# Gathering the first layer in halves of 256 nodes, with the start of a graph kernel written out anew

**Trace summary.** How to read it: one execution, slowest core, us unless ns; L and a number is a source line. 1 busy time by engine, 2 the same in 40 slices (tenths; PEclk the granted TensorE clock), 3 DMA queues, 4 the chain that set the end, 5 groups by cost and what they waited for, 6 DMA issues and landing times.

```text
span 1200.5 us, 17190 instructions
## 1 busy us (share of the span) xinstructions
PE 1094.3 (91%) x6498; PEld 666.6 (56%) x6498; DVE 1000.9 (83%) x1633; ACT 651.0 (54%) x815; POOL 131.2 (11%) x97
## 2 busy tenths in 40 slices
PE   0156899999999999989999999999999999999988
PEld 0122445545545555446666666666666666666677
DVE  6999879779775013989989989989989989989987
ACT  2442433344432212248767767767767767767676
POOL 0582022022021010000010010010010010010010
PEclk9778899999999999999999999999999999999999
DMA  9636646445444010210010010020010010010010
GB/s 224 202 109 185 187 135 187 131 142 184 146 141 140 1 53 27 62 36 28 27 54 27 28 55 29 25 62 27 22 59 27 28 54 27 28 53 28 1 37 19
DMA packets 81765, 91.04 MB, mean 76 GB/s; under 512 B 5393, under 2 KB 72210, under 8 KB 81682
## 3 DMA queue, kind: packets, MB, share of 16 engines
q1 hardware_dynamic: 81682, 89.94, 25.0%
HBM read 64.75 MB, written 25.17 MB: 75 GB/s over the span
## 4 chain that ended last, share of the span: by engine, by line
PE 83%; DVE 10%; DMA 3%; issue 2%; ACT 1%; SPq 0%; DVEq 0%
PE banks L1188 25%; PE banks L726 16%; PE banks L1203 9%; PE banks L1207 9%; PE banks L1205 9%; PE banks L740 5%; PE banks L752 5%; DVE small L391 3%; DMA h2t<-in_x 2%; PE banks L778 2%; PE banks L1175 2%; DVE small L1007 1%; DVE big L428 1%; PE banks L1221 1%; DVE big L995 1%
## 5 line engine op out<-in xcount | busy, mean ns | idle before, releaser
L1188 PE MATMUL banks<-small,h2t 128*128 128x512 f16 x1536 | 369.7, 380 | 5.7 <-DVE big L995 5.3
L1116 ACT ACTIVATE small<-small,exp_bias,exp_scale 128x512 f32<-128x512 f32 x256 | 206.3, 807 | 174.1 <-DVE small L1024 173.7
L1203 PE MATMUL banks<-v_hi,small 128*128 128x257 f16 x1024 | 280.4, 274 | 2.6 <-ACT rows_c L1139 2.6
L1207 PE MATMUL banks<-v_hi,small 128*128 128x257 f16 x1024 | 280.4, 274 | 0.0
L1205 PE MATMUL banks<-v_lo,small 128*128 128x256 f16 x1024 | 279.8, 273 | 0.0
L726 PE MATMUL banks<-big 128*128 128x512 fp8e3 x1024 | 243.0, 392 | 37.0 <-DVE big L428 37.0
L1188 PEld LDWEIGHTS banks<-small,h2t 128*128 128x128 f16 x1536 | 148.4, 98 | 151.2 <-DVE big L995 14.7
L726 PEld LDWEIGHTS banks<-big 128*128 128x128 f16 x1024 | 98.2, 97 | 167.4 <-issue 42.2
L995 DVE SCALAR_TENSOR_TENSOR big<-adj_pair,banks 128x512 f32<-128x512 uint8 x242 | 165.4, 684 | 27.3 <-PE banks L1188 17.0
L1038 DVE TENSOR_TENSOR small<-small 128x512 f16<-128x512 f32 x256 | 181.4, 709 | 2.5 <-ACT small L1124 1.9
L1024 DVE TENSOR_TENSOR small<-big,banks 128x512 f32<-128x512 f32 x242 | 163.6, 679 | 4.1 <-PE banks L1221 4.0
(11 more groups left out here) (124 smaller groups left out, 819.4 us busy)
## 6 DMA issues: line engine op xcount, KB each, us to landing
small<-rows_scratch SPq DMA_DIRECT2D x128, 128.0 KB, 3.1
adj_pair<-in_adj SPq DMA_DIRECT2D x64, 256.0 KB, 2.8
adj_pair<-in_adj SPq DMA_DIRECT2D x16, 512.0 KB, 5.0
rows_scratch<-adj_pair SPq DMA_DIRECT2D x16, 512.0 KB, 2.9
h2t<-in_x SPq DMA_DIRECT2D x8, 512.0 KB, 15.4
small<-in_adj SPq DMA_DIRECT2D x8, 512.0 KB, 5.5
v_lo<-in_adj SPq DMA_DIRECT2D x8, 512.0 KB, 4.4
rows_scratch<-small SPq DMA_DIRECT2D x8, 512.0 KB, 2.9
```

Of the source, the lines that this page charges most:

```text
L1116: nc.scalar.activation(p_32[:, slot, :], p_32[:, slot, :], ACT.Exp, bias=exp_bias[:, :], scale=exp_scale[:, :])\
L1188: last = nc.tensor.matmul(qk_ps[k % QK_RING][:, :], h2t[:, h, s, k * P:(k + 1) * P], t_q[c % 2][:, h, u, :], start=(n == 0), stop=(n == 5))
L1203: nc.tensor.matmul(pv_ps[t][:, 0:D + 1], p_hi[:, slot, q], v_hi[:, k, 0:D + 1], start=(k == 0), stop=False)
L1207: last = nc.tensor.matmul(pv_ps[t][:, 0:D + 1], p_lo[:, slot, q], v_hi[:, k, 0:D + 1], start=False, stop=(k == KT - 1))
```

**Starting point.**

- time, median of 3: 1200.54 us
- the profiled execution's own time: 1202.58 us
- its span: 1200.5 us
- TensorE matmul busy: 1094.3 us (91%)
- VectorE busy: 1000.9 us (83%)
- ScalarE busy: 651.0 us (54%)
- GpSimd busy: 131.2 us (11%)
- mean granted TensorE clock: 0.976

**Reference program.**

```python
# x: 4096 x 256 f32; adj: 4096 x 4096 bool, symmetric, diagonal set, about 32 ones a row
def _L0_gnn_ref(x, real_edge_mask, fake_edge_mask, W1, b1, W2, b2):
    _, idx = jax.lax.top_k(fake_edge_mask.astype(jnp.float32), 16)   # the first 16 neighbours
    res = jnp.sum(x[idx], axis=1) / 16
    return jax.nn.relu((x + res) @ W1 + b1) @ W2 + b2
def _L1_gnn_ref(neuron_states, adjacency, Wq, Wk, Wv):
    q, k, v = (neuron_states @ W.T for W in (Wq, Wk, Wv))
    mask = adjacency.T
    attn = softmax(jnp.where(mask, q @ k.T, -1e30), axis=1)
    return jnp.where(mask, attn, 0.0) @ v
h = jnp.maximum(_layernorm(x), 0.0)
x = x + _L0_gnn_ref(h, adj, adj, W1, b1, W2, b2)
h = jnp.maximum(_layernorm(x), 0.0)
x = x + _L1_gnn_ref(h, adj, Wq, Wk, Wv)
```

**Patch.**

- x is loaded in quarters, and its statistics and normalization run by halves (16 of 32 tiles each).
- The gather of every chunk (`HALF_CHUNKS = 8`) goes in two halves of 256 columns; the first needs only the chunk's first two transposed tiles, and there are twice as many products of half the width.
- The f16 rounding of the normalized x goes from GpSimd to ScalarE (`h_high`).
- For tiles 0, 1 and 3 to 8 the cut's operand is made on VectorE (`over_on_vector`); the scan starts from -16, so the bias drops out.
- The TensorE steps of the scales go from chunk 0's gather into chunk 1's; the first MLP no longer waits for the scales. Some buffers move for that, and half of a column of ones is set later.
- The loops that interleave the engines' work are replaced by lists.

The diff, cut to its core:

```diff
+HALF_CHUNKS = 8
+HC = CH // 2
+EARLY_TILES = [0, 1, 3, 4, 5, 6, 7, 8]
...
         load_nat(0)
+        load_x(0)
+        load_x(1)
         load_nat(1)
...
+        load_x(2)
+        load_x(3)
+        load_nat(2)
+        step(0)
         load_nat(3)
+        step(1)
...
-            nc.gpsimd.tensor_copy(h_j[:, k, 0, :], x_all[:, k, :]).then_inc(h_hi_done, 1)
...
+        def over_on_vector(n):
+
+            nc.vector.tensor_scalar(cum[:, n % 2, :].bitcast(BF16), cum[:, n % 2, :], 0.0, 256.0, ALU.max, ALU.mult)\
+                .then_inc(over_early, 1)
...
+        ln1_stats(0)
+        ln1_stats(1)
+        ln1_var(0)
         scan(1)
+        cut_rows(0)
         fill(1)
-        cut_rows(0)
-        ln1.begin(0)
-        ln1_stats(0)
+        ln1_scale(0)
+        over_on_vector(1)
         cut_rows(1)
-        ln1_var(ln1_stats(1))
         scan(2)
-        ln1_scale()
+        ln1_stats(2)
         fill(2)
+        transpose_rows(0)
+        ln1_stats(3)
+        ln1_var(1)
         scan(3)
-        transpose_rows(0)
+        ln1_scale(1)
         cut_rows(2)
+        transpose_rows(1)
         fill(3)
-        transpose_rows(1)
+        over_on_vector(3)
         cut_rows(3)
         scan(4)
         fill(4)
+        over_on_vector(4)
         transpose_rows(2)
         scan(5)
+        cut_rows(4)
+        transpose_rows(3)
         fill(5)
-        transpose_rows(3)
-        cut_rows(4)
+        over_on_vector(5)
         scan(6)
+        setup_max()
+        cut_rows(5)
         fill(6)
-        setup_max()
-        step(5)
-        step(6)
+        over_on_vector(6)
+        transpose_rows(4)
+        cut_rows(6)
+        scan(7)
+        fill(7)
+        over_on_vector(7)
+        transpose_rows(5)
+        scan(8)
+        cut_rows(7)
+        transpose_rows(6)
+        fill(8)
+        over_on_vector(8)
+        scan(9)
+        cut_rows(8)
+        fill(9)
+        add_rows(0)
+        transpose_rows(7)
+        ln2_scale(0)
+        scan(10)
         setup_scale()
-        step(7)
+        cut_rows(9)
         setup_split()
...
+        def h_high(w):
+            act.wait_ge(h_relu, 4 * (w + 1))
+            nc.scalar.activation(h_j[:, 4 * w:4 * (w + 1), 0, :], x_all[:, 4 * w:4 * (w + 1), :], ACT.Copy)\
+                .then_inc(h_hi_done, 1)
...
+            if c < HALF_CHUNKS:
+                half, w = k // 2 // NW, k // 2 % NW
+                if w == 0:
+                    pe.wait_ge(transposed, TC * c + TC // 2 * (half + 1))
+                if c == 0 and half == 0:
+                    pe.wait_ge(h_lo_done, w + 1)
+                at = slice(half * HC, (half + 1) * HC)
+                tiles = [(4 * w + b, w, b) for b in (k % 2 * 2, k % 2 * 2 + 1)]
...
+            for j, w, b in tiles:
+                for h in range(DH):
+                    for s in range(2):
+                        last = nc.tensor.matmul(res_ps[c % 2][:, h, at], h_j[:, j, s, h * P:(h + 1) * P],
+                                                adj_t[c % 2][:, w, at, b].bitcast(F8),
+                                                start=(j == 0 and s == 0), stop=(j == KT - 1 and s == 1))
...
+        gather(0, 0, 32)
+        mlp_up(0, 0)
+        mlp_up(0, 1)
+        mlp_up(0, 2)
+        gather(1, 0, 1)
+        mlp_up(0, 3)
+        gather(1, 1, 6)
+        mlp_down(0)
+        gather(1, 6, 17)
+        largest()
+        gather(1, 17, 20)
+        spread_scales()
+        gather(1, 20, 21)
+        transpose_h2(0, 0)
...
```

More of the change, by code:

```diff
@@ L208, in layer0, with half_of @@
     var1, std1, inv1, rs1 = part(8, 1)[:, :, 0], part(9, 1)[:, :, 0], part(10, 2), part(12, 2)
-    wq_sb, wk_sb, wv_sb, a_f = (act_t[:, i, :].rearrange("p (h d) -> p h d", h=DH) for i in range(4))
+    def half_of(half):
+        return slice(KT // 2 * half, KT // 2 * (half + 1))
+    late_v = v_hi[:, KT // 2:KT, :].rearrange("p k m -> p (k m)").bitcast(F32)
+    wq_sb, wk_sb, wv_sb, a_f = (late_v[:, i * DH * D:(i + 1) * DH * D].rearrange("p (h d) -> p h d", h=DH)
+                                for i in range(4))
     b2_sb = hid_t[0:1, 0, 0:D]
@@ L222, in layer0 @@
     wvt_ps = mem.banks[:, 3, :].rearrange("p (h d) -> p h d", h=DH)
-    m_ps = mem.banks[:, 4, 0:2 * P + 2]
+    m_ps = mem.banks[:, 6, 0:2 * P + 2]
     b2_ps = mem.banks[:, 5, 0:D]
     w_loaded = sem("mlp_weights_loaded")
-    x_loaded = [sem(f"x_loaded{i}") for i in range(2)]
+    x_loaded = [sem(f"x_loaded{i}") for i in range(4)]
+    ones_set = mem.ones_set
+    bias_loaded = sem("bias_loaded")
     qkv_loaded, shared_consts, zeroed = sem("qkv_loaded"), sem("shared_consts"), sem("zeroed")
@@ L250, in layer0, with scalar_overs @@
     MOVED = 16 * GR
+    def scalar_overs(n):
+        return sum(i not in EARLY_TILES for i in range(n + 1))
     def rows(t, c):
@@ L431, in transpose_rows, with ln1_stats @@
             last.then_inc(transposed, 1)
-        def ln1_stats(half):
-            dve.wait_ge(x_loaded[half], 16 * GR)
-            for k in range(16 * half, 16 * (half + 1)):
+        def ln1_stats(quarter):
+            dve.wait_ge(x_loaded[quarter], 16 * GR)
+            for k in range(8 * quarter, 8 * (quarter + 1)):
                 last = nc.vector.bn_stats(stats1[:, k, :], x_all[:, k, :])
[L437 to L452, removed]
+            if quarter % 2 == 1:
+                last.then_inc(ln1_counted, 1)
+        def ln1_var(half):
+            k = half_of(half)
+            ln1.begin(half)
+            dve.wait_ge(ln1_counted, half + 1)
+            nc.vector.tensor_tensor(sum1[:, k], stats1[:, k, 1], stats1[:, k, 4], ALU.add)
+            nc.vector.tensor_tensor(dev1[:, k], stats1[:, k, 2], stats1[:, k, 5], ALU.add)
+            ln1.then(nc.vector.tensor_tensor(dif1[:, k], stats1[:, k, 1], stats1[:, k, 4], ALU.subtract))
+            ln1.then(nc.vector.tensor_tensor(dif1[:, k], dif1[:, k], dif1[:, k], ALU.mult))
+            ln1.then(nc.vector.scalar_tensor_tensor(dev1[:, k], dev1[:, k], 4.0 / D, dif1[:, k], ALU.mult, ALU.add))
+            nc.vector.tensor_scalar(var1[:, k], dev1[:, k], 0.25, EPS, ALU.mult, ALU.add).then_inc(ln_ready, 1)
@@ L453, in ln1_scale @@
+        def ln1_scale(half):
+            k = half_of(half)
+            dve.wait_ge(std1_done, half + 1)
+            scale_of(ln1, std1[:, k], inv1[:, k, :], var1[:, k], rs1[:, k, :])
+            nc.vector.scalar_tensor_tensor(rs1[:, k, 1], sum1[:, k], -0.5, rs1[:, k, 0], ALU.mult, ALU.mult)\
                 .then_inc(h_scaled, 1)
@@ L530, in setup_split @@
             setup.end()
[L532 to L540, removed]
+        dve.wait_ge(consts, 1)
         scan(0)
@@ L574, in vector @@
+        scan(8)
[10 more added lines that the diff above has]
+        scan(10)
         setup_scale()
-        step(7)
+        cut_rows(9)
         setup_split()
[L577 to L595, removed]
+        transpose_rows(8)
@@ new lines, in vector @@
+        fill(10)
+        scan(11)
+        cut_rows(10)
+        transpose_rows(9)
+        fill(11)
+        scan(12)
+        value_low(0, 0, v_ps[0])
+        value_low(0, 1, v_ps[1])
+        cut_rows(11)
+        fill(12)
+        scan(13)
+        transpose_rows(10)
+        cut_rows(12)
+        fill(13)
+        scan(14)
+        add_rows(1)
+        transpose_rows(11)
+        ln2_scale(1)
+        cut_rows(13)
+        transpose_rows(12)
+        fill(14)
+        scan(15)
+        cut_rows(14)
@@ new lines, in vector @@
+        fill(15)
+        scan(16)
+        value_low(1, 0, v_ps[0])
+        value_low(1, 1, v_ps[1])
+        transpose_rows(13)
+        cut_rows(15)
+        fill(16)
+        scan(17)
+        transpose_rows(14)
+        cut_rows(16)
+        fill(17)
+        scan(18)
+        transpose_rows(15)
+        cut_rows(17)
+        fill(18)
+        scan(19)
+        add_rows(2)
+        transpose_rows(16)
+        ln2_scale(2)
+        cut_rows(18)
+        transpose_rows(17)
+        fill(19)
@@ new lines, in vector @@
+        scan(20)
+        cut_rows(19)
+        fill(20)
+        scan(21)
+        value_low(2, 0, v_ps[0])
+        value_low(2, 1, v_ps[1])
+        transpose_rows(18)
+        cut_rows(20)
+        fill(21)
+        scan(22)
+        transpose_rows(19)
+        cut_rows(21)
+        fill(22)
+        scan(23)
+        transpose_rows(20)
+        cut_rows(22)
+        fill(23)
+        scan(24)
+        add_rows(3)
+        transpose_rows(21)
+        ln2_scale(3)
+        cut_rows(23)
+        transpose_rows(22)
@@ new lines, in vector @@
+        fill(24)
+        scan(25)
+        cut_rows(24)
+        fill(25)
+        scan(26)
+        value_low(3, 0, v_ps[0])
+        value_low(3, 1, v_ps[1])
+        transpose_rows(23)
+        cut_rows(25)
+        fill(26)
+        scan(27)
+        transpose_rows(24)
+        cut_rows(26)
+        fill(27)
+        scan(28)
+        transpose_rows(25)
+        cut_rows(27)
+        fill(28)
+        scan(29)
+        add_rows(4)
+        transpose_rows(26)
+        ln2_scale(4)
```

(308 more changed lines are left out.)

112 lines of the change are left out of this document (44 added, 68 removed).

**Effect.** New time over old: 0.975, so faster.

The changed kernel takes 1170.46 us, the median of four runs (1168.98 to 1172.81), beside 1200.44 us for the kernel before: 0.975 of its time, 95% interval 0.9731 to 0.9769, or 30.0 us less.

A forecast was written before the change was run, and what follows sets the result against it. It took TensorE to bound the kernel from 150 us on, starved before. 28.5 us earlier, less 3 for the halves and 1.5 for a late tile, gave 24 us, so 1176.5 us, range 1166 to 1190.

The forecast's parts named there:

- TensorE was starved early and bounds the rest: TensorE: busy 29.8 of 30 us from 150 us on, starved before, so an earlier start there shortens the end.
- the tiles would come as before: VectorE's transposes: its work stays nearly as it is, tile 7 at about 118 us, tile 9 at about 138.
- a clip on VectorE: Eight clips added on VectorE: 0.6 to 1.2 us each, 5 to 10 us in all.
- The start of chunk 0: Chunk 0's gather: first half from tile 1 near 51 us, second near 70, end near 88 instead of 113.
- The length of chunk 1: Chunk 1 on TensorE: starts near 97 us instead of 118, ends near 144 instead of 172.5.
- The price of the halves: Half-width gather products on TensorE: at most 1024 times 0.003 us, 3 us taken off the gain.
- The 1.5 us for a late tile: Allowance in the sum: 1.5 us taken off the 28.5 us lead for a late tile.
- The steady chunk: After chunk 1: TensorE needs about 44 us a chunk, VectorE about 38, so the lead is kept.
- The way to the other side: VectorE becomes the bound: 2 us clips and ordered waits delay tiles 7 to 11 by 30 us, 1204 us; slower 0.04.

**Why the prediction was right, and where it was not.**

The main cause of the measured 30.0 us: TensorE, which bounds the kernel, stopped starving in the first 140 us. It started the first up-projection at 92.0 us instead of 125.4 and the second at 141.7 instead of 173.6, and kept that lead to the end. Neither the halves nor the other edits do it alone. Gathering in halves lets it use tiles that come no earlier (tile 3 at 74.2 us against 72.7, tile 7 at 116.1 against 117.8), but only with the new orders. Halves put alone into the kernel before gave 1202.97 us against 1201.22. All the new orders at full width (two row adds and one clip shifted so that it runs) gave 1223.71 us. Both together give 1170.46. The mean granted clock rose from 0.976 to 0.995 with it, but the clock by itself is not the gain: executions of the kernel before with a mean of 0.975 to 0.977 took 1199.54 to 1202.93 us, and those with 0.990 took 1200.42 to 1201.97.

**That TensorE was starved early and bounds the rest was right.** The prediction let the lead of the early chunks reach the end nearly whole, and a lead of 31.9 us at the second up-projection became a gain of 30.0 us. At the last up-projection of the first layer, some 280 us later, it was 31.4 us.

**That the tiles would come as before was right.** It put tile 7 near 118 us and tile 9 near 138; they came at 116.1 and 136.9. It priced a clip on VectorE at 0.6 to 1.2 us from a subtraction of 1.22 us; each took 0.69. The Trainium skill, in "VectorE: DVE Perf Modes", section "The perf-mode tier table (the rule you actually need)", lists `tensor_scalar` on 2048 bf16 elements at 693 ns and `tensor_tensor` at 1224 ns. This trace agrees, with 0.69 us for the clip and 1.22 us for the cut.

**The start of chunk 0 was right, its second half 4 us too early.** It was put at 51 and 70 us for the two halves and at 88 for the end; measured were 51.7, 74.3 and 90.8. The second half waited for tile 3, which was there at 72.7 us before and at 74.2 after, so 70 us did not fit the prediction's own step that the tiles come as before.

**The length of chunk 1 was mis-sized; this is the step that cost the accuracy.** The prediction started chunk 1 at 97 us, behind the up-projection, and ended it at 144. It does not say where its 47 us come from; they are the 46.9 us of a steady chunk with a whole up-projection in it. Read so, the up-projection was counted twice, as 5.2 us of it lie ahead of 97. Measured: chunk 1 from 97.2 to 139.0 us, 41.8 us long, instead of an end at 144. The lead at the start of chunk 2 was 33.5 us instead of 28.5.

**The price of the halves was too high.** It took off 3 us. One row of each kernel, before and after:

```profile
141.75 16.42 PE L726 MATMUL banks<-big 128*128 128x512 fp8e3 x72
...
180.76 9.23 PE L974 MATMUL banks<-big 128*128 128x256 fp8e3 x80
```

The next work on TensorE starts at 158.01 and at 189.83 us. So 72 full-width products took 16.26 us, 0.2258 each, and 80 half-width ones 9.07 us, 0.1134 each: two halves cost 0.001 us more, 1.0 us for all 1024 pairs. Weight loading doubled in count and stayed hidden: in the window from 90 to 120 us it was busy 21.4 of 30 us, beside products that were busy 28.8. The Trainium skill says in "TensorE: Matmul & The Clock Gate", section "Step-by-step: what each phase is for", that the next tile's weights load while this tile's matmul runs; the trace agrees.

**The 1.5 us for a late tile did not occur, but another wait did.** Tile 9, which ends the first half of chunk 2, came at 136.9 us, ahead of chunk 2 at 139.0. Instead TensorE waited 1.6 us three times for GpSimd, which makes the low half of the second normalization (of chunks 1 to 3), 4.9 us in all. The steady chunk was also not 44 us long, but 46.9 before from one up-projection to the next; after, it was 48.1 three times and then 45.4 to 46.3.

**What the prediction did not see is why halves alone are worth nothing.** It named VectorE's tiles and the scales as what held TensorE. The first up-projection was in fact held by the order written for ScalarE: the copy of the gathered sums stood behind the clip of tile 10, whose count came at 122.3 us, while the sums lay ready from 113.4. With that one copy moved in the kernel before, it took 1194.18 us against 1200.78. ScalarE's order is only one part of why halves alone gain nothing: with the copy moved and halves put in as well the kernel took 1197.25 us, because VectorE added the rows of chunk 0 only at 138.4 us, behind a scan in its list, TensorE waited 5.4 us for what follows from them, and the 24 products behind that wait ran 2.2 us slower. With six clips put back on ScalarE in the changed kernel it took 1181.73 us instead of 1170.46, though VectorE had 4 us less to do. The Trainium skill, in "TensorE: Matmul & The Clock Gate", section "Architectural detail: the array is 16× 32×32, not 1× 128×128", calls the queues of ScalarE and VectorE strictly first in, first out; the copy that stood ready and yet ran behind the waiting clip agrees. The prediction's sum came out near because the new lists had removed these waits too, which it had not counted: in that step it was lucky.

**The way to the other side was named rightly, but with the wrong trigger.** The prediction feared that VectorE would become the bound through dear clips and waits in its written order. The clips were cheap. The waits are real once TensorE is late: at full width VectorE waited 42.6 us between 100 and 300 us for the down-projection ahead of its row adds, instead of 5.1, and TensorE waited for the tiles behind them.

**What stays open.** What halves are worth by themselves cannot be read off: 53 us separate the changed kernel from its full-width form, but that form keeps an order written for halves. An order written for full width beyond the one moved copy was not tried. The scales' move into chunk 1 and the loading of x in quarters were never put back by themselves, so their shares are not known; the casts' is 4.5 us (1174.99 us with the casts back on GpSimd), the six clips' 11.3 us.

**What to carry to other kernels.**

Where an engine waits for one producer, look first at what stands ahead of that producer's instruction in its own queue: a cheap operation with a late operand holds back everything behind it, and moving it to a fuller engine can pay (six clips of 0.69 us each on VectorE were worth 11.3 us). Splitting a consumer so that it starts on half its input paid here only once the other waits at that place had gone as well; each alone gained nothing or cost time. So test the split together with the order. Where two engines feed each other through fixed lists, a delay of one comes back as a wait of the other; read the waits of both before sizing an edit.

**What the runs showed of the hardware.**

VectorE slows beside GpSimd, unevenly. While GpSimd worked on tensors of 1024 elements a row, the fill's 16-element select took 2.04 us instead of 0.17 and the 2048-element cut 2.97 instead of 1.20, but one long scan took its usual 4.42 us. GpSimd paid there instead: the three subtractions that ran beside that scan and behind it took 10.74 us, where in the kernel before one took as little as 2.12 us. The timeline of the changed kernel, with an undisturbed select for comparison:

```profile
52.03 0.17 DVE L421 SCALAR_TENSOR_TENSOR v_lo<-fill_run,v_lo 128x16 uint8<-128x16 f32 x1
...
52.91 2.97 DVE L437 TENSOR_TENSOR v_lo<-v_lo,small 128x2048 uint16<-128x2048 uint16 x1
...
56.13 4.42 DVE L408 TENSOR_TENSOR_SCAN small<-adj_pair 128x2048 f16<-128x2048 uint8 x1
...
62.55 2.04 DVE L421 SCALAR_TENSOR_TENSOR adj_pair<-fill_run,adj_pair 128x16 uint8<-128x16 f32 x1
```

GpSimd beside it:

```profile
56.44 10.74 POOL L382 TENSOR_TENSOR big<-h2t,big 128x1024 f16<-128x1024 f32 x3 [1.64 <-ACT big L805]
```

With the casts back on GpSimd, a clip, which has one tensor input, slowed too:

```profile
54.76 2.63 DVE L428 TENSOR_SCALAR small<-small 128x2048 bf16<-128x2048 f16 x1
```

The Trainium skill says in "GPSIMD Engine Reference", section "8. Key points", that GpSimd shares its SBUF interfaces with VectorE, with contention for VectorE's instructions in a 2-port perf mode or with two SBUF inputs. The select and the cut have two inputs, and they slowed; the scan has two as well, and did not here. The sizes are these traces' alone, and what decides which engine pays was not tested.

An idle TensorE comes back at a lower clock. In the kernel with halves in two chunks, 12 full-width products took 5.26 us after an idle stretch of 20.2 us, instead of 2.87, near half the rate, as at 1.2 instead of 2.4 GHz. The window from 150 to 180 us, which holds half of that idle stretch and the return, shows a mean granted clock of 0.74. So a wait of TensorE costs more than its length, about 2.4 us more here.
